# Squared-norm matmuls of four tiles issued as four 32-column strips

**Profiler page.** How to read it: one execution, slowest core, us unless ns; L and a number is a source line. 1 busy time by engine, 2 the same in 40 slices (tenths; PEclk the granted TensorE clock), 3 DMA queues, 4 the chain that set the end, 5 groups by cost and what they waited for, 6 DMA issues and landing times. The chain is left out here.

```text
span 3082.0 us, 37530 instructions
## 1 busy us (share of the span) xinstructions
PE 2900.6 (94%) x13822; PEld 2271.0 (74%) x13822; DVE 1735.0 (56%) x2438; ACT 814.6 (26%) x1114; POOL 426.9 (14%) x452
## 2 busy tenths in 40 slices
PE   7999999999998999999568999999997999999995
PEld 6777776666665778888457888888875888888884
DVE  6877766666767767777543444344444444444434
ACT  2333333333334322222032222212133212222211
POOL 0222221111111222222230000000006000000003
PEclk9999999999999999999769999999998999999998
DMA  6565577445346776675142111111114211111112
GB/s 211 194 220 200 192 241 228 138 140 179 129 152 183 184 167 145 144 163 118 40 162 71 48 54 41 54 41 54 47 58 170 108 48 48 48 48 48 47 41 75
DMA packets 236760, 360.61 MB, mean 117 GB/s; under 512 B 53024, under 2 KB 119200, under 8 KB 236640
## 3 DMA queue, kind: packets, MB, share of 16 engines
q1 hardware_dynamic: 221920, 316.00, 34.8%
q0 software_dynamic: 9536, 33.58, 3.0%
q10 hardware_dynamic: 5184, 9.44, 1.1%
HBM read 257.84 MB, written 101.11 MB: 116 GB/s over the span
## 5 line engine op out<-in xcount | busy, mean ns | idle before, releaser
L1422 DVE TENSOR_TENSOR f_acc<-f_o_ps,f_acc 128x512 f32<-128x512 f32 x512 | 346.4, 689 | 243.2 <-PE f_o_ps L1644 243.1
L1626 PE MATMUL f_h_ps<-f_xt_hi,f_w_hi 128*128 128x512 f32 x1024 | 401.9, 392 | 13.6 <-DVE f_xt_lo L1429 13.6
L1644 PE MATMUL f_o_ps<-f_w_hi,f_h_hi 128*128 128x512 f32 x1024 | 401.0, 392 | 14.3 <-DVE f_acc L1422 14.3
L1644 PE MATMUL f_o_ps<-f_w_lo,f_h_hi 128*128 128x512 f32 x1024 | 400.5, 391 | 0.0
L1626 PE MATMUL f_h_ps<-f_xt_lo,f_w_hi 128*128 128x512 f32 x1024 | 400.5, 391 | 0.0
L1644 PE MATMUL f_o_ps<-f_w_hi,f_h_lo 128*128 128x512 f32 x1024 | 400.3, 391 | 0.0
L1626 PE MATMUL f_h_ps<-f_xt_hi,f_w_lo 128*128 128x512 f32 x1024 | 400.3, 391 | 0.0
L577 DVE SCALAR_TENSOR_TENSOR p_stacked<-p_mm,p_bias,p_cs 64x512 f32<-64x512 f32 x384 | 288.0, 750 | 187.0 <-ACT p_squares L730 150.6
L1516 ACT ACTIVATE f_w_hi<-f_raw 128x1024 fp32r<-128x1024 f32 x128 | 135.1, 1055 | 921.1 <-DMA f_raw<-in_w 921.0
L1410 DVE TENSOR_TENSOR f_w_lo<-f_raw,f_w_hi 128x1024 fp32r<-128x1024 f32 x128 | 156.4, 1222 | 341.6 <-ACT f_w_hi L1516 341.6
L489 POOL TENSOR_TENSOR p_stage<-p_stage,p_spread 128x512 f32<-128x512 f32 x128 | 170.6, 1339 | 561.6 <-DMA p_spread<-norm_scratch 552.2
(11 more groups left out here) (177 smaller groups left out, 4587.8 us busy)
## 6 DMA issues: line engine op xcount, KB each, us to landing
f_raw<-in_w SPq DMA_DIRECT2D x128, 512.0 KB, 3.6
p_spread<-norm_scratch SPq DMA_DIRECT2D x256, 128.0 KB, 3.8
feat_scratch<-p_stage SPq DMA_DIRECT2D x128, 256.0 KB, 2.9
p_xt<-in_x SPq DMA_DIRECT2D x32, 512.0 KB, 4.2
h_scratch<-p_h_hi SPq DMA_DIRECT2D x64, 256.0 KB, 4.4
h_scratch<-p_h_lo SPq DMA_DIRECT2D x64, 256.0 KB, 4.7
p_h_hi<-h_scratch SPq DMA_DIRECT2D x64, 256.0 KB, 3.7
p_h_lo<-h_scratch SPq DMA_DIRECT2D x64, 256.0 KB, 4.5
```

The costliest lines, as they stand in the source:

```text
L1422: nc.vector.tensor_tensor(acc[at], o_ps[j % O_BANKS][:], acc[at], ALU.add).then_inc(added, 1)
L1626: last = nc.tensor.matmul(h_ps[b][f][:], a, w, start=(k == 0 and t == 0), stop=(k == KT - 1 and t == 2))
L1644: last = nc.tensor.matmul(o_ps[j % O_BANKS][:], a, b, start=(f == 0 and t == 0), stop=(f == FT - 1 and t == 2))
```

**Timings so far.**

| what | value |
|---|---|
| median of 3 runs | 3080.24 us (3076.78 to 3080.9) |
| the profiled execution, its own time | 3083.82 us |
| its span in the profile | 3082.0 us |
| PE busy over the span | 2900.6 us (94%) |
| DVE / ACT / POOL busy | 56% / 26% / 14% |
| mean granted TensorE clock | 0.97 |
| first norm matmul starts, last one | 59.7 us, 986.7 us |

**Reference program.**

```python
def _softmax_kernel(x, R):
    n = jnp.sqrt(jnp.sum(x * x, axis=-1, keepdims=True))
    x = x / jnp.maximum(n, 1e-06)
    p = jnp.einsum('...d,ed->...e', x, R)
    feats = jnp.concatenate([jnp.sin(p), jnp.cos(p)], axis=-1)
    return feats / math.sqrt(F)

q = (hidden_states @ Wq.T + bq)   # 16 heads of 64; then rotary
k = (hidden_states @ Wk.T + bk)   # 8 heads of 64; then rotary
v = (hidden_states @ Wv.T + bv)
kv = jnp.einsum('bhsf,bhsd->bsfd', kp, v)      # kp, qp: features of k and q
out = jnp.einsum('bhsf,bsfd->bhsd', qp, kv)    # then Wo, layernorm, residual
```

**Change tried.**

`norm(n)` is replaced by `norms(q)`. It runs once in a batch, after the fourth tile was squared, in the place in the queue where the fourth norm matmul stood. Each of its four matmuls uses the same 128x32 constant and writes a strip of 32 partitions of the bank, as a group of its own; the first two rows of a strip are the two heads, the other rows repeat them. Squares need four buffers in place of two; the fourth is the buffer `inverse`, so the square of a batch's fourth tile also waits until the norms before have been stored. Root and reciprocal run over 128 partitions in place of 8, and the eight rows are stored by four transfers in place of one. Small tiles of the later part of the phase move to other addresses.

```diff
-        sums = kept("p_sums", [P, P + 2 * BATCH - 2])
+        sums = kept("p_sums", [P, STRIP])          # STRIP = P // BATCH
...
+            squares += [sb("squares2", [P, TOK_BLOCK]), inverse]
...
             def store_norms(q):
                 sp.wait_ge(bounded, q + 1)
-                sp.dma_start(norm_scratch[q], inverse[0:2 * BATCH, :]).then_inc(norm_stored, 16)
+                for j in range(BATCH):
+                    sp.dma_start(norm_scratch[q, 2 * j:2 * j + 2, :], inverse[j * STRIP:j * STRIP + 2, :]).then_inc(norm_stored, 16)
...
             def spread_norms(e):
-                sp.wait_ge(norm_stored, 16 * (n // BATCH + 1))
+                sp.wait_ge(norm_stored, 16 * BATCH * (n // BATCH + 1))
...
             def invert(q):
-                inv = inverse[0:2 * BATCH, :]
+                inv = inverse[:]
...
             def square(g, n):
                 act.wait_ge(mm_done, g + 1)
-                if n >= 2:
-                    act.wait_ge(norm_done, n - 1)
-                nc.scalar.activation(squares[n % 2][:], mm[g % MM_BANKS][:], ACT.Square, bias=col).then_inc(squared, 1)
+                if n >= BATCH:
+                    act.wait_ge(norm_done, n // BATCH)
+                if n >= BATCH and n % BATCH == BATCH - 1:
+                    act.wait_ge(norm_stored, 16 * BATCH * (n // BATCH))
+                nc.scalar.activation(squares[n % BATCH][:], mm[g % MM_BANKS][:], ACT.Square, bias=col).then_inc(squared, 1)

             def root(q):
-                act.wait_ge(norm_done, BATCH * (q + 1))
-                if q:
-                    act.wait_ge(norm_stored, 16 * q)
-                nc.scalar.activation(inverse[0:2 * BATCH, :], norm_ps[0:2 * BATCH, :], ACT.Sqrt).then_inc(rooted, 1)
+                act.wait_ge(norm_done, q + 1)
+                nc.scalar.activation(inverse[:], norm_ps[:], ACT.Sqrt).then_inc(rooted, 1)
...
-            def norm(n):
-                j, q = n % BATCH, n // BATCH
-                pe.wait_ge(squared, n + 1)
-                if j == 0 and q:
+            def norms(q):
+                pe.wait_ge(squared, BATCH * (q + 1))
+                if q:
                     pe.wait_ge(rooted, q)
-                at = 2 * (BATCH - 1 - j)
-                nc.tensor.matmul(norm_ps[:], sums[:, at:at + P], squares[n % 2][:], start=(j == 0),
-                                 stop=(j == BATCH - 1)).then_inc(norm_done, 1)
+                for j in range(BATCH):
+                    strip = norm_ps[j * STRIP:(j + 1) * STRIP, :]
+                    last = nc.tensor.matmul(strip, sums[:], squares[j][:], start=True, stop=True)
+                last.then_inc(norm_done, 1)
...
-                if tile_of(g - 1) is not None:
-                    norm(tile_of(g - 1))
+                if batch_at(g) is not None:
+                    norms(batch_at(g))
```

More of the change, by code:

```diff
@@ L57, in attention_phase @@
     PIECES = 6 * KT
+    STRIP = P // BATCH
     assert K_TILES == TILES == BATCH and Q_TILES == SLOTS and UNITS == 2 * A_UNITS and ALL % MM_BANKS == 2
@@ L87, in attention_phase @@
         br = kept("m_br", [P, 1])
[L88 to L96, removed]
         with ExitStack() as over:
@@ L139, in attention_phase @@
         wr = sb("wr", [P, width])
+        sb("past_spreads", [P, (1 + SPREADS) * TOK_BLOCK])
+        scores = sb("scores", [P, tiles])
+        scales = sb("scales", [P, tiles, 2])
+        moments2 = sb("moments2", [P, tiles, 2])
+        variances = sb("variances", [P, tiles])
+        stats1 = sb("stats1", [P, HALVES, 6])
+        stats2 = sb("stats2", [P, HALVES, 6])
+        moments1 = sb("moments1", [P, 2])
+        y_small = sb("y_small", [P, 3])
+        y_var, y_rstd, y_shift = y_small[:, 0:1], y_small[:, 1:2], y_small[:, 2:3]
         att_ps = [[ps(f"att_ps{b}{r}", [P, 4 * P]) for r in range(2)] for b in range(2)]
@@ L1680, in shape_constants @@
         "identity": np.eye(P, dtype=f32),
-        "head_sums": np.eye(P + 6, dtype=f32)[6 + lane // HEAD].astype(f32),
+        "head_sums": (lane[:, None] // HEAD == np.arange(P // 4)[None, :] % 2).astype(f32),
         "phase": np.tile(np.repeat(np.array([[0.0, 0.0], [0.25, 0.25 * TURN]], f32), HEAD // 2, axis=0), (P // HEAD, 1)),
```

**Forecast.** TensorE was taken to bound both sweeps: 88 us of norm matmuls replaced by 29 us of strips saves 59 us, cut by some 10% to 53 us, giving 3027 us, range 3012 to 3054 us.

**Outcome.** The kernel now needs 1.1% less time.

The changed kernel takes 3045.24 us (median of 4 runs, 3040.08 to 3048.74) beside 3080.57 us for the kernel before: a ratio of 0.9886, 95% interval 0.9868 to 0.9903, which is 35 us or 1.1% faster. The profiled execution took 3046.84 us.

What follows compares the result with a forecast made beforehand.

Steps and rivals of the forecast that it cites:

- The forecast's own way to the other side: Both sweeps: strips do not overlap, 3.6 us per four, spread delayed 0.5 us a batch, about 3092 us; chance of slower 0.06.
- TensorE bounds the sweeps: Both sweeps: TensorE busy 439.87 of 450 and 483.99 of 485 us, so queue time taken from it comes off the end.
- Strips stream side by side, about 1.2 us a batch: Norm matmuls of both sweeps: four strips overlap, about 1.2 us a batch, 29 us for 24 batches, saving 59 us.
- Taking a norm out frees 0.95 us in the second sweep: TensorE's queue: each norm matmul holds 0.95 us from start to start, 0.86 in the first sweep, 88 us in all.
- What is added lies beside the path: Norm work off TensorE: root and reciprocal hold 0.59 and 3.33 us; added stores and waits do not delay the sweeps.
- The four stores fit in the 12 us before they are needed: Shared buffer: three more transfers of about 0.28 us fit between the store at 723.94 and the square at 737.86.
- About 10% taken off for the first sweep: Mainly first sweep: input chain and TensorE's small waits may not shrink, so the saving is cut to 53 us.
- the 59 us that were forecast before anything was taken off: Both sweeps: 88 us of single norm matmuls replaced by 29 us of strips in 24 batches.

**Why the direction was right and the size was not.**

The forecast was 3027 us, 53 us less, with 3012 to 3054 us as the range; 3045 us were measured, 35 us less. The main cause of the measured outcome is the overlap: four norm matmuls of 32 columns hold TensorE's queue for 0.99 us where four of 122 columns need 3.52 us, and TensorE is what both sweeps wait for. With the strips alone taken back (the four matmuls still in one burst, each 122 columns wide, with eight rows of results as before) the kernel took 3095 us, a ratio of 1.0043 to the kernel before; with the strips it is 0.9886. That difference, 1.6% or some 48 us, is the worth of the overlap. Gathering the norms, the extra buffers and the four stores together brought nothing: the kernel before, with its activation tiles moved to the same 96 bytes past a multiple of 128, has 1.0042. The forecast's own way to the other side, strips that do not overlap, 3.6 us a batch and about 3092 us in all, is what the 122-column burst showed: 3.52 us and 3095 us.

Step by step:

- **TensorE bounds the sweeps.** Right. Time taken from its queue came off the end of the sweeps: a batch of the second sweep fell from 30.28 to 28.22 us.
- **Strips stream side by side, about 1.2 us a batch.** Right, and even cheaper: 0.99 us. The Trainium skill, "TensorE: Matmul & The Clock Gate", Part 3 on packing small matmuls, gives the span of packed matmuls as that of one plus about 4 ns for each further one; the trace agrees in kind, with the first records of the four within 0.02 us and 0.99 us for four beside 0.95 for one.
- **Taking a norm out frees 0.95 us in the second sweep.** Mis-sized. It frees 0.85: from the last product of a slot to the first of the next it took 2.19 us before and 1.34 us in a slot without norms. The pair of 64-column matmuls behind it starts 0.33 us after the product, where the full-width norm had started 0.23 us after it; so the 0.10 us that it costs to go from full width to strips stayed behind when the norm left. With the cheaper strips set against it, this is 0.19 us of the 2.6 us a batch that were forecast for the second sweep, 3 us in all. The Trainium skill, "TensorEngine Tiling (Array Packing)", Key Properties, says that changing the tiling mode drains the engine; the trace fits this with the later start, 0.33 us in place of 0.23, but does not show the drain itself.
- **What is added lies beside the path.** Root and reciprocal did: over 128 partitions in place of 8 they kept their times, 0.60 and 3.34 us beside 0.59 and 3.33. The step failed in two other places, of which the next point has the second. The diff also moved the activation tiles from 64 to 96 bytes past a multiple of 128, and products that stream them went from 0.229 to 0.233 us. Put back to 64 by unused bytes, the changed kernel has batches of 27.86 us in place of 28.22 and takes 0.9854 of the time of before in place of 0.9886; the kernel before with 96 takes 1.0042. Per batch that is 0.36 us in the second sweep and 0.41 in the first, 16 x 0.36 + 8 x 0.41 = 9 us. The forecast had no term for this.
- **The four stores fit in the 12 us before they are needed.** Right inside the sweeps: the square that shares the buffer waits only for its product (4.58 us at 713.43 in the trace after, released by the product). Wrong at the border, where the first sweep ends and the second begins, which the forecast did not look at: there the spread norms hold up GpSimd, then VectorE, then the weights that TensorE waits for. Store to spread went from 1.47 to 3.91 us, where the forecast had reckoned with three more transfers of 0.28 us, and TensorE's wait went from 6.8 to 12.4 us. From the start of the reciprocal to the end of the weight split it took 14.8 us before and 19.8 after. With four stores but full-width matmuls it took 19.9 us, with one store and the tiles at 96 bytes 15.3. So these 5 us come with the four stores and the gathering, not with the strips. They hold 2.4 us between store and spread and 2.1 us in VectorE's weight split, 3.42 us in place of 1.29, in both of these kernels with four stores; in both, GpSimd's products run beside that split, and with one store they do not. With full-width matmuls the wait was 8.5 us all the same, as TensorE came to the border later, 11.6 us after the start of the reciprocal in place of 7.6. The Trainium skill, "SBUF — State Buffer", Terms, says that VectorE and GpSimd arbitrate for a shared port pair and the loser is blocked; the trace agrees as far as two GpSimd products, 3.41 us together, run beside 2.87 of the split's 3.42 us (483.87 to 486.74). Which part of the 5 us the stores alone cause is not shown: a kernel with a single store for the strips was not run.
- **About 10% taken off for the first sweep.** This was not needed there: with the activation tiles back at 64 bytes a batch of the first sweep falls from 58.78 to 56.53 us, 2.25 us, which is 4 x 0.86 less 1.2. The 6 us taken off happened to cover a part of the losses that the forecast did not name; that it came no further off is in part luck.

From the 59 us that were forecast before anything was taken off, some 3 us went with the norms' price, 9 with the addresses and 6 with the wait at the border, which leaves 41 to 42. The sum by the traces gives the same: 16 x 2.06 + 8 x 1.84 - 5.6 = 42 us. The start of the attention stage moved by 39.5 us (982.6 to 943.1); a few batches at the ends of the sweeps gained less, the last one took 33.19 us in place of 32.43. The profiled executions differ by 37.0 us. The feed-forward network, which the change does not touch, took 1456.2 us before and 1460.0 after, and 1457 to 1460 us in the four runs of experiments, so the last few microseconds are scatter.

**What to carry to other kernels.**

Small matmuls with few output columns that stand one by one in a full TensorE queue are worth gathering into strips of 32 columns: here four took 0.99 us where one took 0.95. Price what is removed by the difference of the whole slot, not from start to start, since going from full width to strips has a price (0.10 us here) that moves to the next instruction. When a diff resizes a small tile, look at what its neighbours' addresses become, and look at the stage borders, where a round trip that is hidden in the steady state can be the last wait.

**What was not expected of the hardware.**

The speed of the products (128x512 matmuls) went with where their operands start: 0.228 us from start to start with the activation tiles on a multiple of 128 bytes, 0.229 when the streamed tile starts 64 bytes past one, and 0.233 to 0.234 when it starts 96 past one, or when the stationary one starts 64 or 96 past one, at a granted clock of 0.99 to 1.00 in every stretch that was read. Thirty-two unused bytes made the kernel before 0.42% slower (0.25 to 0.59%), and thirty-two others took the changed kernel from 0.9886 to 0.9838 of the time of before. The runs moved the activation tiles together with every tile that lies behind them; by what mechanism the start counts they do not show.
